# Five Strassen pairs instead of three in the second layer, with their final adds done by accumulating transfers

## The edit

Units 19, 21, 24, 26 and 28 open a Strassen pair in place of 20, 24 and 28; the pairs 19 and 21 touch, and so do 24, 26 and 28. For the ten units of the pairs VectorE no longer adds the tanh to the residual. The residual (the result of layer 0) of each of these chunks is stored to the output as soon as it exists, ScalarE writes the tanh over it in `ring`, and GpSimd issues, for each of the 40 output tiles, a transfer of 256 KB that adds the tanh to what lies in the output. GpSimd ends with a wait for all of them. The copies, combinations, tanhs and operand sums of a pair come in another order in the lists of ScalarE and VectorE.

```diff
@@ -66,7 +66,7 @@
 COUNTED_UP_TO = [sum(map(len, COUNTED[:k])) for k in range(KT + 1)]
 
 
-SHARED = (20, 24, 28)
+SHARED = (19, 21, 24, 26, 28)
 
 
 PRODUCTS = (("x11", None, 0), ("t1", 0, 1), ("t2", 1, 0), ("x21", None, 2), ("t3", 2, 0), ("t4", 4, 0), ("x22", 3, 1))
@@ -76,6 +76,9 @@
 W_SPLITS = tuple((m, j) for m in range(5) for j in range(2))
 W_SPLITS_OF_T1, W_SPLITS_OF_SUMS = 4, 8
 COLS = CHANNELS // 2
+
+
+BY_DMA = tuple(v for u in SHARED for v in (u, u + 1))
 
 
 KEPT = ("x11", "t2", "t3")
@@ -113,7 +116,7 @@
     outputs = [(u, o) for u, k, o in steps if k == KT - 1]
     for u in SHARED:
         at = next(n for n, output in enumerate(outputs) if output[0] > u)
-        outputs[at:at] = [(u, 0), (u, 1), (u + 1, 2), (u + 1, 3), (u, 2), (u, 3), (u + 1, 0), (u + 1, 1)]
+        outputs[at:at] = [(u, 0), (u, 1), (u, 2), (u + 1, 2), (u, 3), (u + 1, 3), (u + 1, 0), (u + 1, 1)]
     output_count = {output: n + 1 for n, output in enumerate(outputs)}
     slots = {item: n % KT if n < SHORT_RING else (n - SHORT_RING + KT) % SLOTS for n, item in enumerate(items)}
     slot_before = {item: next((i for i in reversed(items[:n]) if slots[i] == slots[item]), None)
@@ -240,6 +243,8 @@
         added = sem("added")
         pool_added = sem("pool_added")
         stored = sem("stored")
+        first_stored = sem("first_stored")
+        dma_added = sem("dma_added")
 
         def layer_of(u):
             return u // CHUNKS
@@ -254,12 +259,15 @@
             return u in POOL_UNITS
 
         pool_outputs = [output for output in outputs if by_pool(output[0])]
-        dve_outputs = [output for output in outputs if not by_pool(output[0])]
+        dve_outputs = [output for output in outputs if not by_pool(output[0]) and output[0] not in BY_DMA]
+        dma_outputs = [output for output in outputs if output[0] in BY_DMA]
 
         def sum_made(u, o):
 
             if by_pool(u):
                 return pool_added, pool_outputs.index((u, o)) + 1
+            if u in BY_DMA:
+                return tanh_done, output_count[u, o]
             return added, dve_outputs.index((u, o)) + 1
 
         def resumed(u, k):
@@ -416,6 +424,8 @@
 
             if u in KEPT_AFTER:
                 return parts[u][:, o]
+            if u in BY_DMA:
+                return ring[:, o, chunk_of(u)]
             if u in POOL_UNITS:
                 return th[:, pool_outputs.index((u, o)) % TH_SLOTS]
             if shared(u):
@@ -451,8 +461,15 @@
             for k in range(KT):
                 load_w(1, k)
 
+            for u in dict.fromkeys(u for u, o in outputs):
+                if u + CHUNKS in BY_DMA:
+                    sp.wait_ge(*sum_made(u, KT - 1))
+                    sp.dma_start(out[u].rearrange("k p t -> p k t"), ring[:, :, u]).then_inc(first_stored, 16)
+
             for u in range(CHUNKS, UNITS):
                 c = chunk_of(u)
+                if u in BY_DMA:
+                    continue
                 if u < UNITS - 1:
                     sp.wait_ge(*sum_made(u, 1 if u - 1 in SHARED else KT - 1))
                     sp.dma_start(out[c].rearrange("k p t -> p k t"), ring[:, :, c]).then_inc(stored, 16)
@@ -463,7 +480,7 @@
                     for h, half in enumerate(HALF_CHUNKS):
                         sp.wait_ge(half_added, h + 1)
                         sp.dma_start(out[c, KT - 1, :, half], ring[:, KT - 1, c, half]).then_inc(stored, 16)
-            sp.wait_ge(stored, 16 * (CHUNKS - 1 + KT - 1 + len(HALF_CHUNKS)))
+            sp.wait_ge(stored, 16 * (CHUNKS - len(BY_DMA) - 1 + KT - 1 + len(HALF_CHUNKS)))
 
         @block.gpsimd
         def _(pool):
@@ -534,7 +551,8 @@
                 add(second, o)
             invert(1, KT - 1)
 
-            for u in SHARED:
+            def make_t1(u):
+
                 if pair(u):
                     pool.wait_ge(lo_ready, item_count[SHARED[pair(u) - 1], ("t1", 1)])
                 else:
@@ -542,6 +560,15 @@
                 for j in range(2):
                     pool.tensor_tensor(t1[:, j], ring[:, j, chunk_of(u + 1)], ring[:, j, chunk_of(u)], ALU.subtract)\
                         .then_inc(t1_ready, 1)
+
+            make_t1(SHARED[0])
+            pool.wait_ge(first_stored, 16 * len(BY_DMA))
+            for u, o in dma_outputs:
+                if u in SHARED[:-1] and o == 0:
+                    make_t1(SHARED[pair(u) + 1])
+                pool.wait_ge(tanh_done, output_count[u, o])
+                pool.dma_start(out[chunk_of(u), o], ring[:, o, chunk_of(u)], accum_op=ALU.add).then_inc(dma_added, 16)
+            pool.wait_ge(dma_added, 16 * len(dma_outputs))
 
         @block.tensor
         def _(pe):
@@ -684,13 +711,15 @@
                         act.wait_ge(steps_done, step_count[first, ("t4", 1), o % 2])
                     else:
                         act.wait_ge(combined, combine_count(first, name, o % 2))
-                    sums_of = th_of(u, o)
+                    sums_of = bank_of(first, ("t4", 1), o % 2) if name == "c21" else sum_of(name, o % 2)
                 else:
                     act.wait_ge(steps_done, step_count[u, KT - 1, o])
                     if u in POOL_UNITS:
 
                         act.wait_ge(*sum_made(*pool_outputs[pool_outputs.index((u, o)) - TH_SLOTS]))
                     sums_of = bank_of(u, KT - 1, o)
+                if (u, o) == dma_outputs[0]:
+                    act.wait_ge(first_stored, 16 * len(BY_DMA))
                 act.activation(th_of(u, o), sums_of, ACT.Tanh,
                                bias=bias[:, tile(layer_of(u), o):tile(layer_of(u), o) + 1]).then_inc(tanh_done, 1)
 
@@ -819,19 +848,23 @@
                     squash_each(*[(u - 1, o) for o in range(KT)])
                 high_at(n + 7)
                 keep_product(u, "x11", 0)
-                keep_product(u, "x11", 1)
                 if u - 2 in SHARED:
                     squash_each((u - 1, 0), (u - 1, 1))
+                keep_product(u, "x11", 1)
                 highs_at(n + 8, n + 12)
                 keep_product(u, "t2", 0)
+                highs_at(n + 12, n + 14)
                 keep_product(u, "t2", 1)
-                highs_at(n + 12, n + 15)
+                squash(u, 0)
+                highs_at(n + 14, n + 16)
                 keep_product(u, "t3", 0)
-                high_at(n + 15)
+                squash(u, 1)
                 keep_product(u, "t3", 1)
                 highs_at(n + 16, n + 18)
-                squash_each((u, 0), (u, 1), (u + 1, 2), (u + 1, 3), (u, 2), (u, 3))
-                highs_at(n + 18, n + 21)
+                squash_each((u, 2), (u + 1, 2))
+                highs_at(n + 18, n + 20)
+                squash_each((u, 3), (u + 1, 3))
+                high_at(n + 20)
 
             during_plain(CHUNKS + 1, items.index((CHUNKS + 2, 0)) - KT)
             for u in range(CHUNKS + 2, UNITS):
@@ -974,14 +1007,13 @@
                         dve.wait_ge(lo_ready, item_count[u, ("t2", j)])
                         dve.tensor_tensor(t2[:, j], t2[:, j], ring[:, 2 + j, chunk_of(u)], ALU.subtract).then_inc(t_ready, 1)
 
-            def combine(u, name):
+            def combine(u, name, o):
 
                 product, kept = {"c11": ("x21", "x11"), "c22": ("t1", "t3"), "c12": ("x22", "t2")}[name]
-                for o in range(2):
-                    dve.wait_ge(product_kept, keep_count(u, kept, o))
-                    dve.wait_ge(steps_done, step_count[u, (product, 1), o])
-                    dve.tensor_tensor(sum_of(name, o), bank_of(u, (product, 1), o), sum_of(kept, o), ALU.add)\
-                        .then_inc(combined, 1)
+                dve.wait_ge(product_kept, keep_count(u, kept, o))
+                dve.wait_ge(steps_done, step_count[u, (product, 1), o])
+                dve.tensor_tensor(sum_of(name, o), bank_of(u, (product, 1), o), sum_of(kept, o), ALU.add)\
+                    .then_inc(combined, 1)
 
             def low(u, k):
 
@@ -1168,31 +1200,33 @@
 
             def add_each(*outputs):
                 for u, o in outputs:
-                    add(u, o)
+                    if u not in BY_DMA:
+                        add(u, o)
 
             def lows_at(first, end):
                 for n in range(first, end):
                     low_at(n)
 
-            def prepare(u):
-
-                if u in SHARED:
-                    make_t(u, "t3")
-                    make_t(u, "t2")
-
             def during_plain(u, n):
 
-                if u - 2 in SHARED:
-                    combine(u - 2, "c12")
-                    last = [(u - 2, 2), (u - 2, 3), (u - 1, 0), (u - 1, 1)]
-                else:
-                    last = [(u - 1, o) for o in range(KT)]
-                prepare(u + 1)
-                add_each(*last[:2])
-                low_at(n + 7)
-                add_each(*last[2:])
                 if u + 2 == SHARED[0]:
                     make_ratios()
+                    make_t(u + 2, "t3")
+                    make_t(u + 2, "t2")
+                if u - 2 in SHARED:
```

(49 more changed lines are left out.)

## What the kernel has to compute

```python
# x: (8, 64, 128, 512)
def _gn(v, G=32, eps=1e-5):
    B_, H_, W_, C_ = v.shape
    g = v.reshape(B_, H_, W_, G, C_ // G)
    m = jnp.mean(g, axis=(1, 2, 4), keepdims=True)
    s = jnp.var(g, axis=(1, 2, 4), keepdims=True)
    return ((g - m) / jnp.sqrt(s + eps)).reshape(v.shape)

x = x + jnp.tanh(jnp.einsum('btsd,do->btso', _gn(x), L0_conv_W) + L0_conv_b)
x = x + jnp.tanh(jnp.einsum('btsd,do->btso', _gn(x), L1_conv_W) + L1_conv_b)
```

## The kernel as it stood

| | before |
|---|---|
| time, median of 3 runs | 372.19 us (370.06 to 418.72) |
| the profiled execution's own time | 370.0 us |
| span in the profile, slowest core | 368.2 us |
| spans of the 8 cores | 367.0 to 368.2 us, granted clock 0.999 to 1.000 |
| TensorE matmul busy | 362.0 us (98%) |
| VectorE busy | 305.6 us (83%) |
| ScalarE busy | 225.8 us (61%) |
| GpSimd busy | 80.5 us (22%) |
| chain that ended last | TensorE 89%, DMA queue of SyncE 5%, DMA 4%, VectorE 1% |
| transfers | 35.96 MB, all but 0.30 MB on one hardware queue |

### Its profile

How to read it: one execution, slowest core, us unless ns; L and a number is a source line. 1 busy time by engine, 2 the same in 40 slices (tenths; PEclk the granted TensorE clock), 3 DMA queues, 4 the chain that set the end, 5 groups by cost and what they waited for, 6 DMA issues and landing times.

```text
span 368.2 us, 4628 instructions; the slowest of 8 cores (367.0 to 368.2 us)
## 1 busy us (share of the span) xinstructions
PE 362.0 (98%) x1596; PEld 299.1 (81%) x1596; DVE 305.6 (83%) x543; ACT 225.8 (61%) x352; POOL 80.5 (22%) x65
## 2 busy tenths in 40 slices
PE   8989999999999999999999999999999999999996
PEld 6877788888888888888888888888888888888885
DVE  1699899999999999999579879997995789686942
ACT  2569767773686555544535478686955686377732
POOL 0041715000008970009773301220002000000000
PEclk9999999999999999999999999999999999999999
DMA  7999998000000000000000006033063305411093
GB/s 196 292 353 290 327 314 255 30 2 0 1 2 0 0 2 1 0 3 1 0 2 0 0 2 229 2 116 114 0 230 114 114 2 176 166 71 47 20 312 125
DMA packets 19176, 35.96 MB, mean 98 GB/s; under 512 B 1616, under 2 KB 1872, under 8 KB 19152
## 3 DMA queue, kind: packets, MB, share of 16 engines
q1 hardware_dynamic: 19152, 35.66, 29.7%
HBM read 18.88 MB, written 16.78 MB: 97 GB/s over the span
## 4 chain that ended last, share of the span: by engine, by line
PE 89%; SPq 5%; DMA 4%; DVE 1%; issue 0%; ACT 0%
PE acc L579 29%; PE acc L581 29%; PE acc L580 29%; SPq L439 5%; DMA ring<-x 4%; SPq L445 1%; PE acc L595 0%; PE acc L594 0%; PE acc L593 0%; DVE input_stats L855 0%; DVE x_parts L995 0%; ACT acc L846 0%; DVE ring L1236 0%; DVE w_lo L923 0%; DVE centre L858 0%
## 5 line engine op out<-in xcount | busy, mean ns | idle before, releaser
L579 PE MATMUL acc<-x_parts,w_lo 128*128 128x512 f32 x436 | 170.0, 390 | 1.9 <-DVE w_lo L923 1.8
L581 PE MATMUL acc<-x_parts,w_hi 128*128 128x512 f32 x436 | 169.7, 389 | 0.0
L580 PE MATMUL acc<-x_parts,w_hi 128*128 128x512 f32 x436 | 169.7, 389 | 0.0
L579 PEld LDWEIGHTS acc<-x_parts,w_lo 128*128 128x128 f32 x436 | 81.9, 188 | 19.8 <-DVE x_parts L995 2.6
L633 ACT ACTIVATE x_parts<-ring,moments 128x512 fp32r<-128x512 f32 x95 | 64.8, 717 | 51.2 <-PE acc L581 33.4
L995 DVE SCALAR_TENSOR_TENSOR x_parts<-ring,moments,x_parts 128x512 fp32r<-128x512 f32 x104 | 86.7, 863 | 11.3 <-ACT x_parts L633 9.7
L580 PEld LDWEIGHTS acc<-x_parts,w_hi 128*128 128x128 f32 x436 | 81.9, 188 | 17.0
L581 PEld LDWEIGHTS acc<-x_parts,w_hi 128*128 128x128 f32 x436 | 81.9, 188 | 17.0
L1002 DVE TENSOR_TENSOR ring<-ring,acc 128x512 f32<-128x512 f32 x69 | 44.4, 681 | 10.2 <-ACT acc L694 10.2
L694 ACT ACTIVATE acc<-acc,bias 128x512 f32<-128x512 f32 x69 | 44.5, 657 | 13.4 <-PE acc L581 12.8
L863 DVE BATCH_NORM_STATS2 sum_stats<-ring 128x6 f32<-128x512 f32 x64 | 40.6, 681 | 4.0 <-POOL ring L482 4.0
(11 more groups left out here) (93 smaller groups left out, 324.7 us busy)
## 6 DMA issues: line engine op xcount, KB each, us to landing
ring<-x SPq DMA_DIRECT2D x64, 256.0 KB, 11.8
out<-ring SPq DMA_DIRECT2D x15, 1024.0 KB, 4.8
w_raw<-w SPq DMA_DIRECT2D x8, 256.0 KB, 11.2
out<-ring SPq DMA_DIRECT2D x3, 256.0 KB, 2.1
out<-ring SPq DMA_DIRECT2D x2, 128.0 KB, 1.7
bias<-b SPq DMA_DIRECT2D x1, 4.0 KB, 11.7
```

What stands on the lines that cost most here:

```text
L579: pe.matmul(bank, w_of(u, k, o, 1), x_hi(s), start=opens(u, k), stop=False, skip_group_check=resumes(u, k))
L580: pe.matmul(bank, w_of(u, k, o, 0), x_lo(s), start=False, stop=False, skip_group_check=resumes(u, k))
L581: pe.matmul(bank, w_of(u, k, o, 0), x_hi(s), start=False, stop=closes(u, k), skip_group_check=resumes(u, k)).then_inc(steps_done, 1)
```

## On the chip

Change in run time: +2.4%.

The changed kernel takes 379.2 us (median of 4 runs, 377.7 to 380.2) against 371.1 us before: 1.0235 of its time, with a 95% interval of 1.0204 to 1.0265. It is slower, where 366.8 us was forecast. Medians given here can hold a disturbed execution; the ratios leave them out.

The account below looks back on a forecast made before the run. TensorE was taken to bound layer 1. From 371 us, 5.2 us of removed matmuls were subtracted and about 1 us of waits added: 371 - 5.2 + 1 = 366.8 us, range 364.2 to 371.3 us.

Parts of the forecast that it names:

- Two more pairs remove 5.2 us of TensorE work: Layer 1, bound by TensorE: each further pair removes 12 matmuls, 2.6 us, so two remove 5.2 us from the path.
- VectorE and ScalarE come close to TensorE in touching pairs, which costs about 1 us: Per pair VectorE needs 18.7 us, ScalarE 19.3, TensorE 18.3; about 1 us of waits, mostly around the first two pairs.
- The early stores of the residual cost nothing: Early residual stores to the output lie where the queues are idle; no time was added for them.
- GpSimd has nothing that the path needs: GpSimd's work for other engines: an unstated assumption, with no term in the sum.
- The transfers end in time: GpSimd's accumulating transfers and last wait: no term in the sum; slower by over 2% given 0.11.
- transfers one at a time at 4.2 us each with an end near 400 us: Strongest way to a slower kernel: the last three pairs' 24 accumulating transfers need 101 us where some 67 us are left.
- The 2.1 us of a plain 256 KB store: Landing time of a plain store in the profile before; the slow case took accumulating transfers at twice that.

## Looking back

### Why the prediction was wrong

The main cause is GpSimd's queue for the accumulating transfers. With a space of 1024 bytes no core had more than three in flight, the median one lands after 5.3 us, and GpSimd stands still until they have landed (the transfer at 343.1 us went out after a landing at 342.8 us, the one at 373.5 us after a landing at 373.3 us). So the 24 transfers of the last three pairs, which touch, left late: the last was issued at 373.5 us, 8.4 us after the end of the last matmul, and the program ended 13.0 us behind that matmul in place of 3.1 us. With the transfers left out the kernel took 366.3 us; with all of them and twice the space, 368.4 us; with plain transfers in place of accumulating ones, 367.8 us; as changed, 379.2 us; and the kernel before 371.1 us.

- *Two more pairs remove 5.2 us of TensorE work.* Right where the granted clock is 1.0. Without the transfers the kernel took 4.7 us less than the one before (366.3 against 371.0 us), with 0.9 us of new waits in it.
- *VectorE and ScalarE come close to TensorE in touching pairs, which costs about 1 us.* Right in size for that cause: without the transfers TensorE waited 0.9 us around the first two pairs.
- *The early stores of the residual cost nothing.* Nothing shows otherwise: with them, and without the accumulating transfers, TensorE waited for no more than these 0.9 us between 225 and 345 us.
- *GpSimd has nothing that the path needs.* This was never said, only assumed: the sum had no term for it, and it is the first thing missing. `t1`, the difference of inputs that the second product of a pair takes, stands in the same list behind the transfers. It came 11 to 23 us later than without them, and VectorE stood still while it was made (one instruction took 3.6 us at 267.6 us, one 3.8 us at 298.1 us, one 4.0 us at 317.1 us, all of 0.74 us in the median). TensorE lost 3.7 us more between 225 and 345 us. With `t1` moved up in the list the last matmul came 3.8 us earlier, at 361.3 us, and the time still rose, to 383.0 us, since the queue sets the end.
- *The transfers end in time (left out of the sum, and slower by over 2% given a chance of 0.11).* This is the step that failed. The prediction named a mechanism of this kind, transfers one at a time at 4.2 us each with an end near 400 us, and set it aside without a reason. Accumulating transfers landed after 3.8 us at the least and 5.3 us in the median, and they went out in groups of up to three. The 24 of the last three pairs took 76.4 us from the first issue (300.9 us) to the last landing (377.4 us), 3.2 us each. The pairs make eight tiles ready in 18.3 us, 2.3 us each. A queue a little too slow piles up over touching pairs: the last transfer left 26.9 us after its tanh, and the tail grew by 9.9 us. The 2.1 us of a plain 256 KB store said nothing of an accumulating one.

The two losses add up: 9.9 us of tail and 3.7 us of waits are the 13.6 us between the span with the transfers (378.1 us) and without (364.5 us) on the same core.

All 40 accumulating transfers are on the software queue of the page (5,760 packets); no run here tried one from another engine. On core 3 the plain transfers from GpSimd landed after 2.6 us in the median, the accumulating ones after 5.3 us, twice that.

### What to carry to other kernels

An accumulating transfer takes an addition off VectorE, but it puts a slow queue behind it: compare its rate (here 3.2 us for 256 KB with room for three in flight) with the rate at which tiles become ready in the densest stretch, not on average, and look at the queue's space, `dynamic_dma_scratch_size` (379.2 us here with 1024 bytes, 368.4 us with 2048 bytes and the new layout). What a queue's issuing engine has to compute for others waits behind the transfers in its list and needs a term of its own; moving it ahead does not help while the queue sets the end (383.0 us here, in place of 379.2 us). A final wait on that queue belongs in the sum as a second end beside the last matmul.

### What the runs showed of the hardware

- `dynamic_dma_scratch_size` sets how many accumulating transfers of GpSimd are in flight: 1024 bytes gave at most three of 128x512 float32 on every core, 2048 bytes at most five; with the same layout for both it was three and five again.
- Accumulating costs almost three times the DMA engines' time of a plain write, 1.97 against 0.69 us for 256 KB.
- VectorE instructions stood still while GpSimd made `t1` of the third, fourth and fifth pair: the two of L1004 at 297.4 us took 4.46 us together, where the median of one is 0.74 us; with the transfers left out, none of the ten that match L1004 took more than 1.8 us. It was not so for every `t1`: at 223 us GpSimd's instruction took 4.0 us, and VectorE's six beside it their usual 0.48 and 0.75 us. Beside the issue of transfers alone VectorE kept its usual length too: L966 took 0.74 us at 308.2 us.
- After one wait TensorE ran slower: on core 4 of the changed kernel it stood still for 2.2 us before 318.6 us, and from 320 to 322 us the granted clock was 0.50, with matmuls 0.43 us apart in place of 0.22 us; from 324 us it was 1.00 again. On core 3 the clock stayed at 1.00 through a wait of 1.7 us near 322 us.
- On a chip with a granted clock near 0.9 the queue cost far less: with one layout, five pairs took 395.7 us with 1024 bytes and 394.3 us with 2048 bytes, against 391.1 us for the kernel before; at clock 1.0 it was 379.2 us with 1024 bytes and the old layout, and 368.4 us with 2048 bytes and the new one. The removed matmuls brought nothing there, as the granted clock fell with the change, from 0.93 to 0.90 in the mean of the cores; what lowers it was not tried.
